# Low halves of the LSTM weights made at two other places of the first body, and the lists of the first and last three bodies laid out anew

### What does this kernel compute?

```python
def reference(x, adj, ...):
    # _L0: three slconv layers (128->256->512->128), relu between them, (adj*adj) @ (x W)
    x = _layernorm(x + _L0_gnn_ref(x, adj, adj, L0_gnn_W1, L0_gnn_W2, L0_gnn_W3))
    # _L1: two relu(adj @ (x W + b)), then LSTMs over windows of 1, 2, 3 and 4 rows
    x = _layernorm(x + _L1_gnn_ref(x, adj, Wg0, bg0, Wg1, bg1, Wih, Whh, bih, bhh))
    # _L2: Wh = x W, attention softmax(leakyrelu(Wh a1 + Wh a2^T)) over adj != 0, times Wh
    x = _layernorm(x + _L2_gnn_ref(x, adj, L2_gnn_W, L2_gnn_a))
    # _L3: A_hat @ x, linear, batch norm over all rows, relu, linear, batch norm
    x = _layernorm(x + _L3_gnn_ref(x, adj, ...))
```

### Which lines change?

The two hand-written lists are laid out anew. The same steps stand in each list as before; `ORDER`, the list of bodies 3 to 14, is untouched. VectorE makes the low parts of the four `wih` weights after `("h2b", 0)` of body 0, and those of `whh` and `w1T_l3`, with the LSTM biases, after `("h2a", 1)`; before, all of them came after `("h2b", 1)`. A wait of VectorE on its own earlier result ahead of `wh` is dropped.

```diff
 FIRST = [
     ("ax", 0, 0), ("ax", 1, 0), ("h1", 0, 0), ("h1", 1, 0), ("ah1", 0, 0), ("h2a", 0, 0), ("h2b", 0, 0),
-    ("ah1", 1, 0), ("z", 0, 0), ("h2a", 1, 0), ("h2b", 1, 0), ("oz", 0, 0), ("stats1", 0, 0), ("z", 1, 0),
-    ("norm1", 0, 0), ("oz", 1, 0), ("gax", 0, 0), ("stats1", 1, 0), ("gh", 0, 0), ("norm1", 1, 0), ("ax", 0, 1),
-    ("gah", 0, 0), ("gax", 1, 0), ("ax", 1, 1), ("gh", 1, 0), ("gx", 0, 0), ("h1", 0, 1), ("gah", 1, 0),
-    ("gates", 0, 1), ("gx", 1, 0), ("tanhc", 0, 1), ("hout", 0, 1), ("h1", 1, 1), ("ah1", 0, 1), ("gates", 1, 1),
+    ("z", 0, 0), ("ah1", 1, 0), ("oz", 0, 0), ("h2a", 1, 0), ("stats1", 0, 0), ("h2b", 1, 0), ("norm1", 0, 0),
+    ("z", 1, 0), ("gax", 0, 0), ("oz", 1, 0), ("stats1", 1, 0), ("gh", 0, 0), ("ax", 0, 1), ("norm1", 1, 0),
+    ("gah", 0, 0), ("ax", 1, 1), ("gax", 1, 0), ("gx", 0, 0), ("gh", 1, 0), ("h1", 0, 1), ("gah", 1, 0),
+    ("gates", 0, 1), ("tanhc", 0, 1), ("gx", 1, 0), ("h1", 1, 1), ("rest", 0, 1), ("hout", 0, 1), ("ah1", 0, 1),
...
 LAST = [
...
-    ("agg", 0, 15), ("gah", 1, 15), ("gates", 10, 15), ("agg", 1, 15), ("hout", 10, 15), ("tanhc", 10, 15),
-    ("gx", 1, 15), ("backT", 0, 15), ("backT", 1, 15), ("gates", 0, 16), ("stats2", 0, 16), ("tanhc", 0, 16),
-    ("hout", 0, 16), ("gates", 1, 16), ("tanhc", 1, 16), ("norm2", 0, 16), ("hout", 1, 16), ("rest", 0, 16),
+    ("hout", 10, 15), ("tanhc", 10, 15), ("gah", 1, 15), ("norm3", 1, 15), ("agg", 0, 15), ("backT", 0, 15),
+    ("gates", 0, 16), ("gx", 1, 15), ("agg", 1, 15), ("tanhc", 0, 16), ("hout", 0, 16), ("backT", 1, 15),
+    ("gates", 1, 16), ("stats2", 0, 16), ("tanhc", 1, 16), ("rest", 0, 16), ("hout", 1, 16), ("rest", 1, 16),
...
-    ("backT", 1, 16), ("stats2", 0, 17), ("stats2", 1, 17), ("norm2", 0, 17), ("stat", 1, 16), ("norm2", 1, 17),
-    ("x2T", 0, 17), ("s1", 0, 17), ("s2", 0, 17), ("lrelu", 0, 17), ("x2T", 1, 17), ("wh", 0, 17),
-    ("rowmax", 0, 17), ("s1", 1, 17), ("s2", 1, 17), ("expo", 0, 17), ("lrelu", 1, 17), ("rowmax", 1, 17),
-    ("wh", 1, 17), ("pT", 0, 17), ("att", 0, 17), ("expo", 1, 17), ("pT", 1, 17), ("stats3", 0, 17), ("att", 1, 17),
+    ("backT", 1, 16), ("stats2", 0, 17), ("stats2", 1, 17), ("norm2", 0, 17), ("s1", 0, 17), ("norm2", 1, 17),
+    ("x2T", 0, 17), ("stat", 1, 16), ("s2", 0, 17), ("lrelu", 0, 17), ("rowmax", 0, 17), ("x2T", 1, 17),
+    ("expo", 0, 17), ("wh", 0, 17), ("s1", 1, 17), ("s2", 1, 17), ("pT", 0, 17), ("lrelu", 1, 17),
+    ("rowmax", 1, 17), ("wh", 1, 17), ("att", 0, 17), ("stats3", 0, 17), ("expo", 1, 17), ("pT", 1, 17),
...
 ]
...
-                if step == "wh":
-                    dve.wait_ge(ready["s1"], n + 1)
                 for j in moves(step, VECTOR_MOVES):
...
                         V.tensor_copy(ars, G[0:1, 0, 2 * D:3 * D])
                         chain(V.tensor_copy(wgb, G[0:1, 0, 3 * D:4 * D]))
+                        split_weights(range(3, 3 + SKIPS))
+                    if t == 0 and (step, h) == ("h2a", 1):
+                        split_weights(range(3 + SKIPS, len(SPLITS)))
+                        lstm_biases()
                     if t == 0 and (step, h) == ("h2b", 1):
                         dve.wait_ge(setup_pe, 6)
                         V.tensor_scalar(floor0[:, 0, :], G[:, 1, D:2 * D], -1.0, None, ALU.mult)
                         chain(V.tensor_copy(shift1[:, 0, :], G[:, 2, D:2 * D]))
-                        split_weights(range(3, len(SPLITS)))
-                        lstm_biases()
```

More of the change, by code:

```diff
@@ L76 @@
     ("ax", 0, 0), ("ax", 1, 0), ("h1", 0, 0), ("h1", 1, 0), ("ah1", 0, 0), ("h2a", 0, 0), ("h2b", 0, 0),
[3 rows of a table removed]
-    ("gates", 0, 1), ("gx", 1, 0), ("tanhc", 0, 1), ("hout", 0, 1), ("h1", 1, 1), ("ah1", 0, 1), ("gates", 1, 1),
-    ("tanhc", 1, 1), ("rest", 0, 1), ("hout", 1, 1), ("rest", 1, 1), ("h2a", 0, 1), ("gates", 2, 1), ("hout", 2, 1),
-    ("tanhc", 2, 1), ("h2b", 0, 1), ("inputs", 3, 1), ("gates", 3, 1), ("ah1", 1, 1), ("tanhc", 3, 1),
-    ("rest", 3, 1), ("hout", 3, 1), ("z", 0, 1), ("gates", 4, 1), ("hout", 4, 1), ("tanhc", 4, 1), ("h2a", 1, 1),
@@ L84 @@
[L84 to L103, removed]
@@ L104 @@
-    ("tanhc", 9, 2), ("gx", 0, 2), ("inputs", 10, 2), ("gates", 10, 2), ("gah", 1, 2), ("tanhc", 10, 2),
[3 rows of a table added]
+    ("gates", 0, 1), ("tanhc", 0, 1), ("gx", 1, 0), ("h1", 1, 1), ("rest", 0, 1), ("hout", 0, 1), ("ah1", 0, 1),
+    ("gates", 1, 1), ("hout", 1, 1), ("tanhc", 1, 1), ("rest", 1, 1), ("h2a", 0, 1), ("gates", 2, 1),
+    ("hout", 2, 1), ("tanhc", 2, 1), ("h2b", 0, 1), ("inputs", 3, 1), ("gates", 3, 1), ("tanhc", 3, 1),
+    ("hout", 3, 1), ("z", 0, 1), ("rest", 3, 1), ("gates", 4, 1), ("tanhc", 4, 1), ("hout", 4, 1), ("ah1", 1, 1),
@@ new lines @@
+    ("oz", 0, 1), ("inputs", 5, 1), ("stats1", 0, 1), ("gates", 5, 1), ("hout", 5, 1), ("norm1", 0, 1),
+    ("tanhc", 5, 1), ("h2a", 1, 1), ("inputs", 6, 1), ("gates", 6, 1), ("tanhc", 6, 1), ("hout", 6, 1),
+    ("h2b", 1, 1), ("gates", 7, 1), ("rest", 6, 1), ("tanhc", 7, 1), ("hout", 7, 1), ("z", 1, 1), ("ax", 0, 2),
+    ("gax", 0, 1), ("oz", 1, 1), ("stats1", 1, 1), ("inputs", 8, 1), ("gates", 8, 1), ("gh", 0, 1), ("hout", 8, 1),
+    ("norm1", 1, 1), ("inputs", 9, 1), ("tanhc", 8, 1), ("gah", 0, 1), ("gates", 9, 1), ("tanhc", 9, 1),
@@ new lines @@
+    ("hout", 9, 1), ("gax", 1, 1), ("gx", 0, 1), ("inputs", 10, 1), ("gates", 10, 1), ("ax", 1, 2),
+    ("tanhc", 10, 1), ("hout", 10, 1), ("gh", 1, 1), ("h1", 0, 2), ("backT", 0, 1), ("stats2", 0, 2), ("gah", 1, 1),
+    ("gates", 0, 2), ("gx", 1, 1), ("hout", 0, 2), ("tanhc", 0, 2), ("backT", 1, 1), ("h1", 1, 2), ("gates", 1, 2),
+    ("norm2", 0, 2), ("tanhc", 1, 2), ("hout", 1, 2), ("ah1", 0, 2), ("x2T", 0, 2), ("gates", 2, 2), ("rest", 0, 2),
+    ("s1", 0, 2), ("rest", 1, 2), ("h2a", 0, 2), ("stats2", 1, 2), ("hout", 2, 2), ("s2", 0, 2), ("norm2", 1, 2),
@@ new lines @@
+    ("tanhc", 2, 2), ("inputs", 3, 2), ("gates", 3, 2), ("s1", 1, 2), ("wh", 0, 2), ("tanhc", 3, 2), ("hout", 3, 2),
+    ("x2T", 1, 2), ("h2b", 0, 2), ("lrelu", 0, 2), ("gates", 4, 2), ("rest", 3, 2), ("hout", 4, 2), ("tanhc", 4, 2),
+    ("z", 0, 2), ("rowmax", 0, 2), ("expo", 0, 2), ("s2", 1, 2), ("lrelu", 1, 2), ("inputs", 5, 2), ("ah1", 1, 2),
+    ("gates", 5, 2), ("pT", 0, 2), ("oz", 0, 2), ("stats1", 0, 2), ("h2a", 1, 2), ("inputs", 6, 2), ("hout", 5, 2),
+    ("rowmax", 1, 2), ("tanhc", 5, 2), ("expo", 1, 2), ("att", 0, 2), ("h2b", 1, 2), ("stats3", 0, 2),
@@ new lines @@
+    ("norm1", 0, 2), ("gates", 6, 2), ("hout", 6, 2), ("tanhc", 6, 2), ("norm3", 0, 2), ("rest", 6, 2), ("z", 1, 2),
+    ("gates", 7, 2), ("tanhc", 7, 2), ("wh", 1, 2), ("hout", 7, 2), ("oz", 1, 2), ("inputs", 8, 2), ("pT", 1, 2),
+    ("stats1", 1, 2), ("gates", 8, 2), ("att", 1, 2), ("tanhc", 8, 2), ("norm1", 1, 2), ("hout", 8, 2),
+    ("gax", 0, 2), ("agg", 0, 2), ("stats3", 1, 2), ("inputs", 9, 2), ("gh", 0, 2), ("gates", 9, 2),
+    ("norm3", 1, 2), ("gax", 1, 2), ("gah", 0, 2), ("hout", 9, 2), ("tanhc", 9, 2), ("gh", 1, 2), ("stat", 0, 2),
@@ L105 @@
+    ("inputs", 10, 2), ("gx", 0, 2), ("agg", 1, 2), ("gates", 10, 2), ("gah", 1, 2), ("tanhc", 10, 2),
     ("hout", 10, 2), ("stat", 1, 2), ("gx", 1, 2), ("backT", 0, 2), ("backT", 1, 2),
@@ L108 @@
 LAST = [
[L109 to L118, removed]
[3 rows of a table removed]
@@ L122 @@
-    ("hout", 8, 15), ("gax", 1, 15), ("stats3", 1, 15), ("inputs", 9, 15), ("gah", 0, 15), ("gates", 9, 15),
-    ("norm3", 1, 15), ("gh", 1, 15), ("inputs", 10, 15), ("hout", 9, 15), ("tanhc", 9, 15), ("gx", 0, 15),
-    ("agg", 0, 15), ("gah", 1, 15), ("gates", 10, 15), ("agg", 1, 15), ("hout", 10, 15), ("tanhc", 10, 15),
-    ("gx", 1, 15), ("backT", 0, 15), ("backT", 1, 15), ("gates", 0, 16), ("stats2", 0, 16), ("tanhc", 0, 16),
-    ("hout", 0, 16), ("gates", 1, 16), ("tanhc", 1, 16), ("norm2", 0, 16), ("hout", 1, 16), ("rest", 0, 16),
@@ L127 @@
[L127 to L136, removed]
@@ L137 @@
-    ("gates", 10, 16), ("stat", 0, 16), ("hout", 10, 16), ("tanhc", 10, 16), ("agg", 1, 16), ("backT", 0, 16),
-    ("backT", 1, 16), ("stats2", 0, 17), ("stats2", 1, 17), ("norm2", 0, 17), ("stat", 1, 16), ("norm2", 1, 17),
-    ("x2T", 0, 17), ("s1", 0, 17), ("s2", 0, 17), ("lrelu", 0, 17), ("x2T", 1, 17), ("wh", 0, 17),
-    ("rowmax", 0, 17), ("s1", 1, 17), ("s2", 1, 17), ("expo", 0, 17), ("lrelu", 1, 17), ("rowmax", 1, 17),
-    ("wh", 1, 17), ("pT", 0, 17), ("att", 0, 17), ("expo", 1, 17), ("pT", 1, 17), ("stats3", 0, 17), ("att", 1, 17),
@@ L142 @@
-    ("stats3", 1, 17), ("norm3", 0, 17), ("norm3", 1, 17), ("agg", 0, 17), ("agg", 1, 17), ("stat", 0, 17),
-    ("stat", 1, 17),
+    ("ax", 0, 15), ("gates", 0, 15), ("ax", 1, 15), ("tanhc", 0, 15), ("hout", 0, 15), ("h1", 0, 15),
+    ("stats2", 0, 15), ("gates", 1, 15), ("tanhc", 1, 15), ("hout", 1, 15), ("rest", 0, 15), ("h1", 1, 15),
+    ("ah1", 0, 15), ("norm2", 0, 15), ("gates", 2, 15), ("h2a", 0, 15), ("stats2", 1, 15), ("rest", 1, 15),
```

(24 more changed lines are left out.)

### What did one profiled run look like?

One profiled execution on the slowest core, in us unless ns is written; L12 is line 12 of the kernel. 1 busy time (PEld: TensorE's weight loads), 2 busy tenths in 40 slices (PEclk: granted clock), 3 DMA queues, 4 the chain that ended last, 5 costly groups with the idle time before them and its releaser, 6 DMA issues.

```text
span 1421.7 us, 25202 instructions
## 1 busy us (share of the span) xinstructions
PE 1354.3 (95%) x8676; PEld 1195.2 (84%) x8676; DVE 1195.9 (84%) x3631; ACT 933.7 (66%) x1973; POOL 287.8 (20%) x427
## 2 busy tenths in 40 slices
PE   8899999999999999999999999999999999867976
PEld 7789898989898989999898989898989988754443
DVE  3668889888989888888988888988888888886777
ACT  4456676676757666666667675756666666755858
POOL 0111211212121212111121212121211112210057
PEclk9899999999999999999999999999999999988999
DMA  3000000101000000001010100000000100045424
GB/s 114 16 8 9 16 31 2 45 1 38 8 31 16 31 16 16 31 9 38 2 44 1 38 9 31 15 31 16 16 31 9 38 1 16 16 154 201 148 99 169
DMA packets 29887, 55.42 MB, mean 39 GB/s; under 512 B 3394, under 2 KB 4676, under 8 KB 29636
## 3 DMA queue, kind: packets, MB, share of 16 engines
q1 hardware_dynamic: 29764, 53.84, 10.8%
HBM read 28.66 MB, written 25.17 MB: 38 GB/s over the span
## 4 chain that ended last, share of the span: by engine, by line
PE 81%; DVE 12%; ACT 4%; POOL 2%; issue 1%; SPq 0%; DMA 0%; ACTq 0%; DVEq 0%; POOLq 0%
PE G L829 30%; PE F L723 12%; PE F L734 7%; PE F L907 4%; PE F L820 3%; PE F L711 2%; PE F L702 2%; PE F L813 2%; PE F L692 2%; PE F L752 2%; PE F L746 2%; PE F L758 2%; PE F L807 2%; PE F L790 2%; PE F L766 1%; PE F L740 1%
## 5 line engine op out<-in xcount | busy, mean ns | idle before, releaser
L987 ACT ACTIVATE G<-G,gbias 128x512 f32<-128x512 f32 (+2 forms) x448 | 239.9, 539 | 118.8 <-PE G L829 118.0
L829 PE MATMUL G<-XW,wih 128*128 128x256 f32 (+2 forms) x1584 | 293.0, 323 | 5.7 <-DVE XW L1296 3.3
L829 PEld LDWEIGHTS G<-XW,wih 128*128 128x128 f32 x1584 | 240.1, 190 | 25.3 <-DVE XW L1296 4.9
L829 PE MATMUL G<-hs,whh 128*128 128x256 f32 (+2 forms) x1152 | 207.0, 315 | 0.3 <-DVE hs L1301 0.2
L589 POOL TENSOR_TENSOR XW<-H,XW 128x256 fp32r<-128x256 f32 (+1 forms) x112 | 103.3, 941 | 470.7 <-ACT XW L995 469.0
L723 PE MATMUL F<-y2T,w 128*128 128x512 f32 x768 | 191.2, 398 | 7.0 <-DVE y2T L1171 7.0
L829 PEld LDWEIGHTS G<-hs,whh 128*128 128x128 f32 x1152 | 171.7, 189 | 8.2 <-DVE hs L1306 0.5
L723 PEld LDWEIGHTS F<-y2T,w 128*128 128x128 f32 x768 | 140.1, 188 | 40.0 <-issue 10.1
L1000 ACT ACTIVATE tanhc<-cell 128x512 f32<-128x512 f32 (+2 forms) x176 | 89.9, 511 | 52.1 <-DVE cell L1270 28.4
L734 PE MATMUL F<-w,h2T 128*128 128x128 f32 x1024 | 119.5, 275 | 0.0
L734 PEld LDWEIGHTS F<-w,h2T 128*128 128x128 f32 x1024 | 118.1, 192 | 1.2
(11 more groups left out here) (195 smaller groups left out, 2807.9 us busy)
## 6 DMA issues: line engine op xcount, KB each, us to landing
xin<-in_x SPq DMA_DIRECT2D x32, 256.0 KB, 2.6
x_dram<-x SPq DMA_DIRECT2D x32, 256.0 KB, 2.0
hpre_dram<-E SPq DMA_DIRECT2D x32, 256.0 KB, 2.0
X<-hpre_dram SPq DMA_DIRECT2D x8, 1024.0 KB, 9.4
X<-x_dram SPq DMA_DIRECT2D x8, 1024.0 KB, 5.6
out_rows<-fin SPq DMA_DIRECT2D x32, 256.0 KB, 2.0
AGG<-in_l_wihT SPq DMA_DIRECT2D x1, 1024.0 KB, 7.1
AGG<-in_l_whhT SPq DMA_DIRECT2D x1, 768.0 KB, 7.7
```

Source lines behind the costliest of these rows:

```text
L829: i = mm(o, weights[:, a, g * D:(g + 1) * D], data[d], start=first and (a, d) == PASSES[0], stop=last and (a, d) == PASSES[-1], skip_group ...
L987: act.activation(gact[:, 0:width] if g == GATE_G else G[:, g, 0:width], G[:, g, 0:width], ACT.Tanh, bias=gbias[:, p - 1, g:g + 1], scale=1 ...
```

### How fast was the old version?

| | before |
|---|---|
| time, median of 3 | 1421.4 us (1420.81 to 1422.79) |
| the profiled execution | 1423.57 us, span 1421.7 us |
| TensorE busy | 1354.3 us, 95% |
| VectorE busy | 1195.9 us, 84% |
| ScalarE busy | 933.7 us, 66% |
| GpSimd busy | 287.8 us, 20% |
| mean granted TensorE clock | 0.982 |
| chain that ended last | TensorE 81%, VectorE 12%, ScalarE 4%, GpSimd 2% |

### Did it help?

Run time stayed within half a per cent, down by 0.20%.

| | before | after |
|---|---|---|
| time, median | 1420.76 us (22 runs, 1418.73 to 1423.17) | 1417.72 us (22 runs, 1415.26 to 1421.26) |
| ratio to before | | 0.9980 (95% interval 0.9974 to 0.9986) |
| span of the profiled execution | 1421.7 us | 1413.9 us |
| mean granted clock in it | 0.982 | 0.989 |

The change made the kernel 0.2% faster, about 3 us. The two profiled spans lie 7.8 us apart, which is more than the medians do. The profile of after comes from an execution near the fast end of its spread (1415.74 us), that of before from one near the slow end (1423.57 us), so the difference of the two spans isn't the effect of the change.

A forecast was written before the change was run, and what follows sets the result against it. TensorE, 95% busy, was taken to set the pace, so only its idle start and end could give time: 1421.4 - 6.5 (front) - 2.5 (bodies 16 and 17) = 1412.4 us, with 1408 to 1418 us for 8 times in 10.

The forecast's parts named there:

- The block of weight parts stalls TensorE, and the clock falls behind the gap: Body 0, 40 to 50 us: TensorE idles 4.9 us at clock 0.67; saving about 3 us of gaps plus most of 3.7 us.
- The new order of body 0 is needed to hide VectorE's work: Body 0: z and oz of half 0 go first, about 9.5 us of matmuls, under which VectorE makes low parts and normalises.
- Bodies 1 and 2 were full and can give nothing; they pass the gain on: Bodies 1 and 2: TensorE hardly idles there, so no gain of their own; the gain from body 0 passes through.
- Bodies 16 and 17 gain 2.5 us: Last bodies: first gates start before gx of half 1 and agg, which fill the LSTM chain's wait; 2.5 us together.
- The dropped wait is worth nothing: VectorE's wait on its own earlier result ahead of wh: dropping it was to change the time by nothing.
- The forecast's own strongest case against itself: Body 0's short chains delayed, clock saving nothing; last bodies hold attention chain back 4 us: 1425 us; slower by over 0.2%: 0.04.
- the clock drop in body 0 that it feared: Body 0, in the opposing case: weight parts delay its short chains, so the clock drops again and saves nothing.

### Why was the prediction right about the front and wrong about the sum?

The forecast was 1412.4 us, a gain of 9.0 us; the measured gain is about 3 us, to 1417.72 us. The time lies inside the stated range (1408 to 1418 us), near its edge, and the direction was right; the size is a third of the forecast. The measured outcome is one large gain, of which the new lists give a part back. The low weight parts taken out of VectorE's way give 5.4 us (1415.86 us with their new places alone). With the new first list added to them the kernel took 1417.32 us, since bodies 1 and 2 became 1.8 us longer. With the last list added too, which was to bring 2.5 us, it took 1417.72 us.

- The block of weight parts stalls TensorE, and the clock falls behind the gap: right, and in size too. The forecast gave 6.5 us for the front, about 3 us of gaps and the rest for the clock; from the first `h2a` to the first gates of body 1 the trace went from 41.97 to 35.83 us, 6.1 us less, of which 3.1 us are idle time and 3.0 us faster matmuls. TensorE's wait ahead of the second `oz` fell from 3.90 to 0.52 us and the granted clock between 40 and 50 us rose from 0.67 to 1.00.
- The new order of body 0 is needed to hide VectorE's work: not so. With the new places alone and the old order the same stretch took 36.10 us, within 0.3 us of the whole change. The order alone, with the block in its old place, took 38.37 us: TensorE waited 3.07 us ahead of `gax` instead, but the granted clock stayed at 1.00. So the new order is one way to keep the clock up and no way to close the gap; moving the block does both.
- "Bodies 1 and 2 were full and can give nothing; they pass the gain on": this is the first step that failed. They can give nothing, but they can lose, and the forecast put their loss at nothing. They took 144.8 us in the three kernels with the new first list as it stands and 143.0 us in the three with the old, 1.8 us of the gain given back. In body 2 the new list places VectorE's normalisation of layer 2's output while GpSimd does three subtractions: the four instructions took 2.73 us instead of 1.11 us, and TensorE waited 1.01 us for what stood behind them. The new last list has two more such overlaps (2.50 and 1.99 us). With the three normalisations moved a few places back, so that they took 1.11 us again, the kernel took 1415.28 us, 2.4 us less than the whole change by medians of different rounds; its trace shows 1.5 us of that, 0.76 us in bodies 1 and 2 and 0.71 us in body 15. With one such overlap put into the kernel that has the new places alone, bodies 1 and 2 took 1.14 us more, and the instructions 1.17 us more, while the time of the whole kernel didn't change beyond the noise (1416.80 us, intervals overlapping). So the slowing is shown to cost TensorE time, but only 0.76 us of the 1.8 us; about 1.0 us stays without a shown cause.
- Bodies 16 and 17 gain 2.5 us, since the first gates of body 16 no longer stand behind `gx` of half 1 and `agg`: this is the second step that failed, and the larger one. The gain didn't come. With the new last list alone the kernel was 2.4 us slower (ratio 1.0017, interval 1.0008 to 1.0026), and put on top of the new places and the new first list it changed the time by 0.4 us, which is within the noise. The gates do start earlier, but the work moved behind them didn't fill the waits: TensorE's idle time in body 16 went from 8.3 us before (8.8 us with the old last list behind the new front) to 9.7 us, and its wait at the start of body 17 from 3.31 to 5.42 us. With the three normalisations moved, the idle time is 9.0 us and the wait still 5.43 us, so the overlaps made a part of the one and nothing of the other; the order itself makes that wait. Why the loss is 2.4 us in one setting and nearly nothing in the other stays open.
- The dropped wait is worth nothing: nothing in the traces speaks against it, but it wasn't tried alone.

The forecast's own strongest case against itself, 1425 us, was half right: the last bodies were a place of loss, though it named the attention chain as the cause and 4 us as the size, and the clock drop in body 0 that it feared didn't come (1.00 from the first `h2a` to the first gates of body 1). The forecast had no term for one engine slowing another. The rows that it rested on don't show one, but the trace of before does: no normalisation was slowed there, while a step of the attention (`lrelu`) took up to 1496 ns beside GpSimd's subtractions, against 688 ns at the median.

The Trainium skill, page "SBUF — State Buffer", section "SBUF: two separate sides", says that VectorE and GpSimd share one pair of SBUF ports, that certain VectorE instructions take it, and that the engine that comes second waits for the whole instruction of the first. The traces agree in kind: VectorE's normalisation (SBUF to SBUF, one instruction 340 ns) was stretched to up to 907 ns beside GpSimd subtractions of a median 867 ns, each stretched instruction ended 0.08 to 0.09 us after a subtraction did, and GpSimd's three subtractions took 2.61 us, no longer than the 2.65 us of the same three with the normalisation moved away. Which port was held by whom isn't in any trace here.

### What carries over to other kernels?

When an order of work is laid out anew, price each instruction by what runs beside it and not by its usual length: compare, line by line, the longest duration in the two traces, since a median (340 ns in both) hides it. Do the same within the one trace that there is before a change: a line with a longest duration far above its median (1496 against 688 ns here) says which engines slow each other. Test the parts of a change one by one: the smallest part, the new places of the weight parts, was worth more (5.4 us) than the whole (3 us). And a part of a schedule that is full already can only pass a gain on or lose from it, so a new order there needs a reason of its own.

### What did the runs show of the hardware that wasn't expected?

- Four VectorE normalisations of 128x128, 1.11 us by themselves, took 2.73, 2.50, 2.28 and 1.99 us when GpSimd subtracted beside them, while GpSimd's own work was not visibly slower. In the trace of the whole change eight instructions were stretched so, and each ended 0.08 to 0.09 us after the end of a subtraction.
- In the kernel before, all 384 instructions of that line took 317 to 385 ns. Twelve of them overlapped a subtraction too, but only its last 0.2 to 0.3 us, and the normalisation at 256.51 us took its usual 1.11 us (the subtractions ran from 254.21 us for 2.50 us). So it isn't any overlap that costs.
- After a TensorE wait of 3.90 us the granted clock was 0.67 between 40 and 50 us; with that wait at 1.41 us it was 1.00. With a wait of 3.07 us, in the kernel with the new first list alone, it was 1.00 from 40 to 60 us too.
- The first `h2a` started at 16.7 to 18.7 us from kernel to kernel, with no relation to the lists; two profiled spans can differ by this alone.
